# Last chunk's transposes in three banks with gates pair by pair, router products ahead of the last transposes, activation tables asked for earlier

**Trace summary.** One profiled execution on the slowest core, in us unless ns is written; L12 is line 12 of the kernel. 1 busy time (PEld: TensorE's weight loads), 2 busy tenths in 40 slices (PEclk: granted clock), 3 DMA queues, 4 the chain that ended last, 5 costly groups with the idle time before them and its releaser, 6 DMA issues.

```text
span 2437.0 us, 31818 instructions
## 1 busy us (share of the span) xinstructions
PE 2215.7 (91%) x10936; PEld 1627.4 (67%) x10983; DVE 1128.4 (46%) x3023; ACT 615.8 (25%) x1125; POOL 812.3 (33%) x984
## 2 busy tenths in 40 slices
PE   4247999999999999999999999599999999996997
PEld 3113444465455456777777778489999999995776
DVE  6986778800000010433333333477676676752122
ACT  0055656521120001323232333201111121202221
POOL 1287888711113000000000000376666666650200
PEclk9998999999999999999999999799999999997999
DMA  4001221133113322000000011243333333311000
GB/s 109 0 1 55 69 94 42 51 105 123 55 40 107 108 81 70 1 11 2 11 1 11 1 32 41 71 110 97 89 96 93 97 93 97 92 47 36 11 22 21
DMA packets 110241, 139.85 MB, mean 57 GB/s; under 512 B 16113, under 2 KB 95930, under 8 KB 109962
## 3 DMA queue, kind: packets, MB, share of 16 engines
q1 hardware_dynamic: 86842, 79.72, 10.5%
q0 software_dynamic: 19968, 57.96, 8.8%
q10 hardware_dynamic: 3280, 0.21, 0.1%
HBM read 110.69 MB, written 27.16 MB: 57 GB/s over the span
## 4 chain that ended last, share of the span: by engine, by line
PE 81%; DVE 7%; issue 4%; POOL 3%; ACT 2%; DVEq 2%; DMA 2%; SPq 0%; PEld 0%; POOLq 0%; PEldq 0%
PE ps L662 21%; PE ps L860 14%; PE ps L877 10%; PE ps L795 7%; PE ps L812 7%; PE ps L835 6%; PE ps L976 4%; PE ps L962 3%; PE ps L684 3%; PE ps L641 1%; DVE hbs L1380 1%; POOL hau L500 1%; DVEq L1389 1%; DVE slot L1380 1%; PE ps L773 1%
## 5 line engine op out<-in xcount | busy, mean ns | idle before, releaser
L558 POOL DMA_INDIRECT hau<-node_table,idx_src x416 | 396.1, 952 | 987.5 <-issue 869.1
L860 PE MATMUL ps<-hbs,hau 128*128 128x256 f32 x1600 | 406.4, 380 | 0.0
L877 PE MATMUL ps<-hau 128*128 128x192 f32 x1664 | 338.2, 329 | 22.4 <-issue 15.7
L877 PEld LDWEIGHTS ps<-hau 128*128 128x128 f32 x1664 | 291.9, 191 | 47.0 <-issue 17.3
L860 PEld LDWEIGHTS ps<-hbs,hau 128*128 128x128 f32 x1600 | 294.4, 190 | 22.4
L1575 DVE TENSOR_TENSOR hau<-ps,hau 128x384 f32 x416 | 231.1, 556 | 166.0 <-PE ps L877 154.1
L662 PE MATMUL ps<-slot,hau 128*128 128x512 bf16 (+2 forms) x1179 | 245.0, 352 | 3.9 <-DVE slot L1380 2.9
L1530 DVE SCALAR_TENSOR_TENSOR hbs<-ps,rout,hbs 128x256 f32<-128x256 f32 x200 | 89.0, 481 | 324.0 <-PE ps L795 324.0
L1131 ACT ACTIVATE slot<-ps,bn_t,bn_s 128x640 f32<-128x640 f32 x160 | 141.1, 884 | 271.1 <-PE ps L812 152.8
L1097 ACT ACTIVATE hau<-zero_bf 128x4096 f32<-128x4096 bf16 x25 | 90.2, 3615 | 462.7 <-PE ps L860 462.7
L500 POOL TENSOR_SCALAR hau<-iota_w,hau 128x128 bf16<-128x128 f32 x236 | 174.0, 744 | 83.5 <-PE ps L643 50.1
(11 more groups left out here) (264 smaller groups left out, 2697.0 us busy)
## 6 DMA issues: line engine op xcount, KB each, us to landing
slot<-counts SPq DMA_DIRECT2D x4, 3200.0 KB, 12.5
hbs<-counts SPq DMA_DIRECT2D x3, 3200.0 KB, 12.6
hau<-node_table,idx_src POOLq DMA_INDIRECT x416, 2.8
counts<-slot SPq DMA_DIRECT2D x2, 3200.0 KB, 11.7
counts<-hbs SPq DMA_DIRECT2D x2, 3200.0 KB, 11.7
hbs<-in_x SPq DMA_DIRECT2D x2, 3072.0 KB
counts<-slot SPq DMA_DIRECT2D x2, 2400.0 KB, 9.2
hbs<-counts SPq DMA_DIRECT2D x2, 2400.0 KB, 10.5
```

The costliest lines, as they stand in the source:

```text
L558: g.indirect_dma_start(out=ring[:, q % SLOTS, t % 4, :], out_offset=None, in_=node_table[:, :], in_offset=bass.IndirectOffsetOnAxis(ap=idx ...
L860: mm = pe.matmul(ps[:, 4 + tile % 2, 0:D], sums[:, h * RELS + r, p0:p0 + P], rw[h][:, r, :], start=(i == 0), stop=(i == HALVES * RELS - 1))
L877: mm = pe.matmul(ps[:, t % 4, h * MW:(h + 1) * MW], ring[:, q % SLOTS, t % 4, h * P:(h + 1) * P], spots[:, t % MBUF, :], start=True, stop= ...
```

**Timings so far.**

| what | value |
|---|---|
| median of 3 executions | 2438.71 us (2438.15 to 2441.76) |
| the profiled execution | 2438.68 us, span 2437.0 us, mean granted TensorE clock 0.977 |
| TensorE busy | 2215.7 us (91%) |
| VectorE busy | 1128.4 us (46%) |
| GpSimd busy | 812.3 us (33%) |
| ScalarE busy | 615.8 us (25%) |
| shares of the chain that ended last | PE 81%, DVE 7%, issue 4%, POOL 3%, ACT 2%, DVEq 2%, DMA 2% |
| granted clock, 1540 to 1552 us | 0.50, with 8.30 us of TensorE work |
| granted clock, 2213 to 2226 us | 0.65, with 10.13 us of TensorE work |
| granted clock, 2226 to 2241 us | 0.60, with 0.58 us of TensorE work |
| granted clock, 2241 to 2249 us | 0.69, with 7.97 us of TensorE work |
| granted clock, 2249 to 2262 us | 1.00, with 12.99 us of TensorE work |

**Computes.**

```python
def reference(x, src, dst, edge_type_16, edge_weight1, ...):
    x = x + _L0_gnn_ref(_layernorm(x), ...)      # three GCN layers
    x = x + _L0_ffn_ref(_layernorm(x)[None], ...)  # 8 experts, dense, softmax weights
    x = x + _L1_gnn_ref(_layernorm(x), edge_weight1, weight, gate_weight, src, dst, edge_type_16)
    x = x + _L1_ffn_ref(_layernorm(x)[None], Wr, br, W1, b1, W2, b2, gamma, beta)[0]
    return x

def _L1_gnn_ref(h, norm, weight, gate_weight, src, dst, rel_type):
    msg = einsum('nf,rfo->rno', h, weight)[rel_type, src] * norm
    gate = sigmoid(einsum('nf,rf->rn', h, gate_weight)[rel_type, src])[:, None]
    return relu(segment_sum(msg * gate, dst, n_nodes))

def _L1_ffn_ref(x, ...):                     # B = 1, S = 3125, E = 8, TOP_K = 2
    logits = mean(x, axis=1) @ Wr + br       # one routing for all nodes
    w = softmax(logits)
    w = softmax(w * where(w * N > capacity, capacity / (w * N), 1.0))
    top_w, top_i = top_k(w, 2);  top_w = softmax(top_w)
    # the two chosen experts: gelu(x @ W1[e] + b1[e]) @ W2[e] + b2[e], weighted by top_w
    return layer_norm(out + x, gamma, beta)
```

**Change tried.** The last chunk's three pairs of transposes go to PSUM banks 0, 1 and 2 instead of all to bank 7, so that none waits for the eviction of the pair before; its gate products begin with the first pair's eviction. The router products move ahead of the 25 last transposes in TensorE's order, and ScalarE computes the two softmax exponentials after 3 and after 9 of its 25 evictions. ScalarE gets activations of one column whose results nobody reads, with Sqrt, Sigmoid, Exp and Gelu, each ahead of the place where that function is needed next.

```diff
--- before.py
+++ after.py
@@ -223,6 +223,7 @@
     zero_bf = sb("zero_bf", [P, 4 * P], BF16)
     row_mask = sb("row_mask", [P, TILES])
     zero_f = sb("zero_f", [P, 2])
+    spare = sb("spare", [P, 2])
     node_id = sb("node_id", [P, TILES])
     dstc = sb("dstc", [P, GROUPS, GE])
     wgtc = sb("wgtc", [P, GROUPS, GE])
@@ -839,9 +840,23 @@
                     pe.wait_ge(turn_ev, turns[0])
                     router(c + 1)
             experts_out(c * E0 + (E0 - 1), E0 - 1)
-        for u in (0, 2, 4):
-            turn_rows(ln_row[2], (CHUNKS - 1) * CHUNK, u)
-        gate_products(CHUNKS - 1)
+
+        pe.wait_ge(l2_ev, CHUNKS * E0 * 2 + 2)
+        for i, u in enumerate((0, 2, 4)):
+            n = min(2, CHUNK - u)
+            pe.wait_ge(ln_row[2], (CHUNKS - 1) * CHUNK + u + n)
+            for j in range(n):
+                for h in range(HALVES):
+                    mm = pe.transpose(ps[:, i, (2 * j + h) * P:(2 * j + h + 1) * P], rows[:, u + j, h * P:(h + 1) * P],
+                                      ident[:, :])
+            mm.then_inc(turn_mm, 1)
+        for u in range(CHUNK):
+            if u % 2 == 0:
+                pe.wait_ge(turn_ev, turns[0] + u // 2 + 1)
+            for h in range(HALVES):
+                mm = pe.matmul(ps[:, 7, D + u * RELS:D + (u + 1) * RELS], gate_xs[:, h, u * P:(u + 1) * P],
+                               rg[:, h, :], start=(h == 0), stop=(h == 1))
+        mm.then_inc(gate_mm, 1)
 
         def mean_products(c):
             for u in range(CHUNK):
@@ -928,6 +943,11 @@
             mm = pe.matmul(ps[:, 6 + h, 0:1], ident[:, :], zero_f[:, 0:1], start=False, stop=True,
                            skip_group_check=True)
         mm.then_inc(mean_mm, 1)
+        pe.wait_ge(mean_ev, 1)
+        pe.wait_ge(ld_mix2, 64)
+        for h in range(HALVES):
+            mm = pe.matmul(ps[0:1, 6, 0:E0], mean_t[:, h:h + 1], wr1[:, h, :], start=(h == 0), stop=(h == 1))
+        mm.then_inc(log_mm, 1)
         for k in range(TILES):
             pe.wait_ge(rows_copied, k + 1)
             if k >= 4:
@@ -937,12 +957,6 @@
             for h in range(HALVES):
                 mm = pe.transpose(ps[:, k % 4, h * P:(h + 1) * P], xn[:, k, h * P:(h + 1) * P], ident[:, :])
             mm.then_inc(back_tr_mm, 1)
-
-        pe.wait_ge(mean_ev, 1)
-        pe.wait_ge(ld_mix2, 64)
-        for h in range(HALVES):
-            mm = pe.matmul(ps[0:1, 6, 0:E0], mean_t[:, h:h + 1], wr1[:, h, :], start=(h == 0), stop=(h == 1))
-        mm.then_inc(log_mm, 1)
         pe.wait_ge(wsel_in, 1)
         pe.matmul(ps[:, 6, 16:16 + TOP_K], ones[0:1, :], small[:, 8, 0:TOP_K],
                   start=True, stop=True).then_inc(wsel_mm, 1)
@@ -1059,11 +1073,11 @@
             pos = T0[n] + u
             mid_part(TILES + pos, r1[:, pos % 4, :], h_in[n // STRIPS + 1][:, CS[strip(n)] + u, :, :])
 
-        def turn_out(c, u, dst, n):
+        def turn_out(c, u, dst, n, bank=7):
             act.wait_ge(turn_mm, n + 1)
             many = min(2, CHUNK - u)
             act.activation(dst.rearrange("p h (v n) -> p h v n", n=P),
-                           ps[:, 7, 0:many * D].rearrange("p (v h n) -> p h v n", h=HALVES, n=P),
+                           ps[:, bank, 0:many * D].rearrange("p (v h n) -> p h v n", h=HALVES, n=P),
                            ACT.Copy).then_inc(turn_ev, 1)
 
         turns = [0]
@@ -1075,7 +1089,7 @@
 
         def into_gate_xs(c, u):
             n = min(2, CHUNK - u)
-            turn_out(c, u, gate_xs[:, :, u * P:(u + n) * P], turns[0])
+            turn_out(c, u, gate_xs[:, :, u * P:(u + n) * P], turns[0], u // 2 if c == CHUNKS - 1 else 7)
             turns[0] += 1
 
         def gates_to_table(c):
@@ -1144,7 +1158,10 @@
                             ln_sqrt(1, c + 1)
                         if c < CHUNKS - 1 and e in (5, 6, 7):
                             into_xs(c + 1, 2 * (e - 5))
+
+        act.activation(spare[:, 0:1], zero_f[:, 0:1], ACT.Sqrt)
         ln_sqrt(2, CHUNKS - 1)
+        act.activation(spare[:, 1:2], zero_f[:, 0:1], ACT.Sigmoid)
         for u in (0, 2, 4):
             into_gate_xs(CHUNKS - 1, u)
         gates_to_table(CHUNKS - 1)
@@ -1161,15 +1178,25 @@
                     k = c * CHUNK + u
                     act.wait_ge(ln_row[3], k + 1)
                     act.activation(xn[:, k, :], rows[:, u, :], ACT.Copy).then_inc(rows_copied, 1)
-        for k in range(TILES):
-            act.wait_ge(back_tr_mm, k + 1)
-            act.activation(xt[:, :, k * P:(k + 1) * P], ps[:, k % 4, 0:D].rearrange("p (h n) -> p h n", h=HALVES),
-                           ACT.Copy).then_inc(back_tr_ev, 1)
-        for i in range(2):
-            act.wait_ge(exp_in, i + 1)
-            act.activation(small[:, 1, :], small[:, 1, :], ACT.Exp).then_inc(exp_out, 1)
+        act.activation(spare[:, 0:1], zero_f[:, 0:1], ACT.Exp)
+
+        def turn_back(lo, hi):
+            for k in range(lo, hi):
+                act.wait_ge(back_tr_mm, k + 1)
+                act.activation(xt[:, :, k * P:(k + 1) * P], ps[:, k % 4, 0:D].rearrange("p (h n) -> p h n", h=HALVES),
+                               ACT.Copy).then_inc(back_tr_ev, 1)
+
+
+        turn_back(0, 3)
+        act.wait_ge(exp_in, 1)
+        act.activation(small[:, 1, :], small[:, 1, :], ACT.Exp).then_inc(exp_out, 1)
+        turn_back(3, 9)
+        act.wait_ge(exp_in, 2)
+        act.activation(small[:, 1, :], small[:, 1, :], ACT.Exp).then_inc(exp_out, 1)
+        turn_back(9, TILES)
         act.wait_ge(exp_in, 3)
         act.activation(small[:, 9, 0:1], small[:, 9, 0:1], ACT.Exp).then_inc(exp_out, 1)
+        act.activation(spare[:, 1:2], zero_f[:, 0:1], ACT.Gelu)
         act.wait_ge(sel_ev, 1)
 
         def hidden(c, with_sqrt):
```

**Effect.** The kernel needs nearly the same time, 0.47% less.

The kernel after takes 2427.81 us (median of 6, 2423.99 to 2431.89), the kernel before in the same runs 2438.9 us: ratio 0.9953, 95% interval 0.9943 to 0.9963, so 11 us (9 to 14 us) less. The profiled execution has a span of 2426.0 us against 2437.0 us.

What follows compares the result with a forecast made beforehand. The prediction took the kernel as TensorE-bound over most of the span, with serial chains setting the end at the last chunk's gates and the routing. 3.1 + 8.1 + 0.5 = 11.7 us less gave 2427.0 us, range 2424.0 to 2430.5.

Steps and rivals of the forecast that it cites:

- The term was 8.1 us: Routing: router products and exponentials moved ahead of transposes and evictions; second exponential near 2221.4 instead of 2229.46 us, 8.1 us earlier.
- Predicted were 3.1 us: Last chunk's gates: with three banks the gate products start at about 1542.65 instead of 1545.75 us; gates 3.1 us earlier.
- early Sqrt and Sigmoid loads would bring nothing: Last chunk's gates: the Sqrt and Sigmoid table loads were already hidden, so asking for them early gives nothing.
- The Exp load was counted within the routing: Routing: the first exponential waits behind 25 evictions and a 1.28 us table load, within the 8.1 us.
- The term of 0.5 us for the Gelu load and the shorter idle stretch: Expert products: Gelu load leaves their start and TensorE's idle stretch gets shorter, worth perhaps 0.5 us together.
- I count no regained clock: Expert products: no gain from TensorE's clock was counted beside the 0.5 us for Gelu load and shorter idle stretch.
- Simply 3.1 us earlier: Edge stage, some 650 us long, behind the last chunk's gates: it should simply start 3.1 us earlier.

**Why the prediction was right, and where its terms were off.**

**Main cause.** The kernel is 11 us faster (2427.81 us, ratio 0.9953, interval 0.9943 to 0.9963), and 7.8 of them come from the routing's chain, which no longer queues behind the last 25 tiles: the stretch from the mean vector to the second exponential fell from 12.64 us to 4.82 us. With that reordering alone, on the kernel before, the stretch was 5.77 us and the kernel took 2432.16 us against 2437.68 us, ratio 0.9977 (0.9967 to 0.9986). Another 2.8 us come from the last chunk's gates. What is left is 0.3 us of a table load, and differences between executions that cancel in part.

**It takes both engines' orders.** The prediction put the gain on the router products and on the exponentials together, each behind its engine's earlier work. With the router products ahead on TensorE and ScalarE's exponentials still after 25 evictions, the stretch was 11.86 us and the kernel took 2434.42 us. So 7.0 of the 7.8 us appear only once ScalarE's queue is reordered as well. The term was 8.1 us and measured 7.8. It counted 0.35 us for each of the six evictions between the exponentials, the mean of all 25; these six took 2.52 us, 0.42 us each, as they follow transposes that run while TensorE's granted clock is at 0.50.

**The last chunk's gates.** Predicted were 3.1 us, measured 2.81 us: from the first normalised row to the Sigmoid 7.36 us instead of 10.17. The term was 0.3 us too large: it let the gate products begin with the first eviction, but they stand behind all ten transposes in TensorE's order. The first gate product came 3.04 us after that row and not 2.59, as the ten transposes held TensorE for 2.37 us although the first eviction was over at 1541.93 us; the 20 products took 4.29 us and not 4.45, which gave 0.16 us back. With only this part of the change added to the kernel before, the stretch was 7.37 us and the profiled span 2.9 us shorter. Its timed ratio of 0.9996 (0.9986 to 1.0005) does not show that by itself, but with the one bank and the products behind all three evictions put back into the kernel after the ratio was 0.9973 (0.9962 to 0.9985) instead of 0.9953.

**The tables.** That early Sqrt and Sigmoid loads would bring nothing held: without them the stretch to the Sigmoid was 7.36 us, the same. The Exp load was counted within the routing, rightly: without the early load the stretch to the second exponential was 5.76 us instead of 4.82. The trace of the kernel before with the reordering alone has 1.28 us for the load itself, from 0.02 us behind the eviction before it to 0.01 us ahead of the next activation, and 0.95 us more on the path. The Trainium skill, page "ScalarE: Activation LUTs", section "What ACT_TABLE_LOAD costs", gives about 1283 ns for the load, and about 2.66 us with a drain for a switch of sets. The trace confirms the first figure; no such drain stands before or behind the load here.

**The expert products.** The term of 0.5 us for the Gelu load and the shorter idle stretch was too small: the stretch from the biases' transposes to the first product of the second expert layer took 20.29 us instead of 21.23. The load is the smaller part of these 0.94 us. In the kernel before it ran on ScalarE at 2246.03 us, and TensorE's weight loads then waited for it once (engine, tile, line, releaser: us in all, times, longest):

```profile
PEld ps L962 <- ACT hau L1182: 0.5, 1, 0.5
```

The larger part is TensorE's clock, which the prediction put at nothing ("I count no regained clock"). It was at 0.50 for 3.6 us of this stretch instead of 4.9, and half of the difference, 0.7 us, is what that gives; 0.3 us are left for the load. The gain by the clock is luck and not the change's doing. The time at 0.50 was 3.3 us with the early table loads alone on the kernel before, where TensorE's idle stretch is as long as before, and 6.0 us in the kernel after with the old gates (one bank, products behind all three evictions), where it is as short as after; the stretch took 20.13 us and 21.50 us. In the kernel after without its early table loads it was 5.9 us, and TensorE waited for no Gelu load there.

**The edge stage.** "Simply 3.1 us earlier" failed by 1.6 us: it took 654.19 us instead of 652.58. Neither the gathers nor the shifted buffers did that; the granted clock fell twice in it instead of once. At four places in the stage TensorE sums one chunk's rows for the mean, with 20 products of one column. In the kernel after two falls follow such a group (start us, us, engine, line, what):

```profile
1740.90 2.29 PE L866 MATMUL ps<-row_mask,rows 128*128 128x1 f32 x20
...
1995.68 2.29 PE L866 MATMUL ps<-row_mask,rows 128*128 128x1 f32 x20
```

Windows of 10 us of the same trace (us, length, busy us and count of PE, PEld, DVE, ACT, POOL, granted clock, DMA share, GB/s):

```profile
1740.00:1750.00 10.00, 10.00 (x54) 9.46 (x53) 5.41 (x17) 3.62 (x1) 4.52 (x5) 0.83 0.25 70
1990.00:2000.00 10.00, 10.00 (x61) 9.46 (x60) 5.02 (x17) 3.62 (x1) 4.71 (x5) 0.96 0.32 85
2000.00:2010.00 10.00, 10.00 (x48) 9.18 (x47) 6.26 (x20) 0.00 (x0) 5.68 (x6) 0.87 0.26 71
```

The kernel before has one fall, behind the products at 1744.51 us:

```profile
1740.00:1750.00 10.00, 10.00 (x57) 9.41 (x56) 6.30 (x20) 3.62 (x1) 4.95 (x5) 0.88 0.26 72
1750.00:1760.00 10.00, 10.00 (x51) 9.29 (x51) 6.07 (x20) 0.00 (x0) 5.67 (x6) 0.95 0.31 85
```

The kernel after without its early table loads has the same products at 1742.20 and 1995.30 us and no fall behind them, and its edge stage took 650.85 us:

```profile
1742.00:1752.00 10.00, 10.00 (x63) 9.54 (x62) 6.41 (x20) 3.62 (x1) 5.54 (x7) 1.00 0.28 75
1992.00:2002.00 10.00, 10.00 (x64) 9.54 (x63) 6.12 (x20) 3.62 (x1) 5.21 (x6) 1.00 0.26 70
2002.00:2012.00 10.00, 10.00 (x55) 9.28 (x54) 6.53 (x21) 0.00 (x0) 6.63 (x8) 1.00 0.36 99
```

Each fall costs 1.7 us. From one of the four groups of products to the next it is 126.55 or 126.56 us where no fall lies between and 128.23 or 128.24 us where one does, in every trace: 128.24, 126.55, 126.55 in the kernel before and 128.23, 126.55, 128.23 in the kernel after. The stretch ahead of the first group (190.16 and 190.09 us) and the one behind the last (81.08 and 81.09 us) hardly differ, so the falls are the whole difference. The stage took 650.9 us without a fall while TensorE is full (also with the old gates in the kernel after, 650.86), 652.4 to 652.6 with one (the kernel before, with the new gates alone, three banks and products pair by pair, 652.63, with the early table loads alone 652.57), 654.1 to 654.2 with two (the kernel after, and the kernel after with the exponentials behind all evictions). The number of falls goes with no part of the change in these traces, of which there is one for each kernel: with the new gates alone the stage starts as early as in the kernel after and has one fall.

**The sum.** Against the forecast the terms of the gates and of the routing fell 0.3 us short each, and the profiled execution lost 1.6 us in the edge stage. It won 0.73 us before the change begins, where the code is the same, 0.44 us more than was counted in the expert products, 0.2 us behind them and 0.1 us in short stretches between. So the sum came to 11.0 us instead of 11.7, and the time was 2427.8 us where 2427.0 were forecast. The total fits so closely partly by luck, because such differences cancel; what the change does by itself is 10.9 us (7.8 for the routing, 2.8 for the gates, 0.3 for the load).

**What to carry to other kernels.**

A short dependent chain that is queued behind bulk work has to be moved ahead on every engine that it passes; moving it on one is worth nothing while the next still has its bulk work in front. Take the gain of such a move from the events at its ends, not from the total: here a stage's 2.8 us were plain in the trace and within the noise of the timed medians. Where evictions or products run through one bank in turns at the end of a stage, more banks and a consumer that begins with the first piece shorten the tail by the rounds in between. The consumer begins no sooner than its place in the engine's order allows: here it waited for all ten transposes.

**What the runs showed of the hardware.**

- TensorE's granted clock fell from 2.4 to 1.2 GHz (1.00 to 0.50) for about 3.4 us inside a stage in which TensorE was busy 10.00 of 10 us: none, one or two falls per edge stage, 1.7 us each. All eight falls in the eight traces began right behind the 20 one-column products that sum a chunk's rows, at their end or up to 1.3 us after it. Such a group stands at four places in each stage, so 8 of 32 were followed by a fall. What decides between them is open, and moving or merging these products was not tried.
- The Trainium skill, page "TensorE: Matmul & The Clock Gate", "Part 1: The HAM clock gate", names two states of the clock, 1.2 and 2.4 GHz. The 1 us windows of these traces agree: they read 0.50 or 1.00 wherever no change falls into them. Readings such as 0.83 are means over a stretch that holds a change.
- During the 50 transposes the clock rose from 0.50 to 1.00, with TensorE busy throughout, in the kernel after at about 2221 us (windows of 1 us, columns as above):

```profile
2220.00:2221.00 1.00, 1.00 (x6) 1.00 (x6) 0.84 (x6) 0.92 (x3) 0.00 (x0) 0.50 0.00 0
2221.00:2222.00 1.00, 1.00 (x10) 0.86 (x9) 0.81 (x5) 0.96 (x5) 0.00 (x0) 0.96 0.00 0
```

- The gates' store of 40 KB took 1.9 us from issue to landing in six of the eight kernels, and 3.2 us in the two that have the old gates together with the new routing order. In these two the instruction queue moved a piece in the same stretch, in the other six it did not. From the DMA view of the kernel before with the routing's order alone, 1548 to 1556 us:

```profile
q8 instruction: 1, 0.02, 0.8%
...
node_table<-gates ACTq DMA_DIRECT2D x1, 40.0 KB, 3.2
```

  That a fetch of instructions delays the store is likely, but was not tested by itself. In the trace with the routing's order alone the store's 1.3 us stand on the way to the first gather; if the timed executions have them too, the 5.5 us between the medians understate that order by as much.
